# Gated delta-rule attention: residual in f16 passes, y normed ahead of its transposition, heads summed in PSUM

### What is the reference?

```python
qkv = x @ Wqkv; z = x @ Wz; a = x @ Wa; b = x @ Wb
q, k, v = split(silu(causal_conv4(qkv)))
g = -exp(A_log) * softplus(a + dt_bias); beta = sigmoid(b)
q = l2norm(q) * DK ** -0.5; k = l2norm(k)
def step(S, (q_t, k_t, v_t, g_t, b_t)):
    S = S * exp(g_t)
    S = S + k_t[:, None] * ((v_t - k_t @ S) * b_t)[None, :]
    return S, q_t @ S
y = scan(step) * silu(z)
y = y * rsqrt(mean(y * y, -1) + EPS) * norm_w
x = layernorm(x + y @ Wout)
```

### Which lines change?

The scalar that norms y is applied to y by GpSimd (new step YN) before the transposition, so the projection sums both heads in PSUM and VectorE adds one result of 512 columns per batch. A is kept as an f16 copy and an f16 rest, W0 as f16, and the residual is two f16 passes per head. The biases of the decays are added by GpSimd, so that one exponential of 768 columns takes the place of four; the f16 copy of A moves from ScalarE to GpSimd, and VectorE forms the rest. The order tables JOBS, CHAIN and LOADS are new throughout.

```diff
-         + [("W0", 0), ("AW", 0), ("CO", 0), ("X", 1), ("W0", 1), ("AW", 1), ("CO", 1), "O", "YT", "SS"])
-ALL = 130
+         + [("W0", 0), ("AW", 0), ("CO", 0), ("X", 1), ("W0", 1), ("AW", 1), ("CO", 1), "O", "SS", "YN", "YT"])
+ALL = 120
...
-    "K0": [("mask", "pool", 0), ("exp", "act", 1), ("product", "pe", 2), ("decay0", "dve", 2), ("decay1", "dve", 3)],
-    "K1": [("product", "pe", 0), ("decay", "dve", 1), ("diagonal", "pool", 1), ("float16", "act", 2)],
+    "K0": [("bias", "pool", 0), ("mask", "pool", 0), ("exp", "act", 1), ("product", "pe", 2), ("decay0", "dve", 2), ("decay1", "dve", 3)],
+    "K1": [("product", "pe", 0), ("decay", "dve", 1), ("diagonal", "pool", 1), ("float16", "pool", 2), ("rest", "dve", 2)],
     "V": [("transpose", "pe", 0), ("half", "act", 0), ("full", "act", 1)],
-    "O": [("project", "pe", 1), ("add0", "dve", 1), ("add1", "dve", 2)],
+    "O": [("project", "pe", 1), ("add", "dve", 1)],
...
+        Al_last = own("Al_last", [P, B, 2, P], f16)
+        Al = [(Rh[b][:, :, 1, :], Al_last[:, b, :, :]) for b in range(B)]
+        W_half = [AP1[b][:, 0, 0, :].bitcast(f16).rearrange("p (h t) -> p h t", h=2) for b in range(B)]
...
-                        masked_decays(t, i)
+                        (shifted_rows if name == "bias" else masked_rows)(t, i)
                     elif kind == "K1":
-                        unit_diagonal(t, r, m, i)
-
-                def masked_decays(b, i):
+                        (unit_diagonal if name == "diagonal" else half_copy)(t, r, m, i)
+
+                def shifted_rows(b, i):
                     s, n = b % 2, b // 2
                     if b == 0:
 
-                        if not first(i):
-                            for q in range(2):
-                                pool.wait_ge(e_done[q], i * 2)
-                        else:
+                        if first(i):
                             pool.wait_ge(G_done, 2)
-                            pool.wait_ge(masks_done, 1)
-                            pool.wait_ge(in_l, 16)
-                        apart(pool)
                         nc.gpsimd.tensor_copy(bcur[:, :, :], bias[:, :, ds(i * 2, 2)]).then_inc(bcur_done, 1)
+                    pool.wait_ge(bcur_done, i + 1)
                     pool.wait_ge(Gb_in, i * 32 + 32)
                     if not first(i) or n:
                         pool.wait_ge(e_done[s], i * 2 + n)
-                    Gv = Gb[:, :, b * S:(b + 1) * S]
-                    nc.gpsimd.tensor_tensor(gm[s][:, :, 0:S], Gv, M0[:, :].rearrange("p (o t) -> p o t", o=1)
-                                            .to_broadcast((P, 2, S)), ALU.add)
-                    nc.gpsimd.tensor_tensor(gm[s][:, :, S:], Gv[:, :, P:S], M1[:, :].rearrange("p (o t) -> p o t", o=1)
-                                            .to_broadcast((P, 2, P)), ALU.add).then_inc(gm_done[s], 1)
+                    apart(pool)
+                    for h in range(2):
+                        for c in range(2):
+                            to = gm[s][:, h, c * S:c * S + (S, P)[c]]
+                            last = nc.gpsimd.tensor_scalar(to, Gb[:, h, b * S + c * P:(b + 1) * S],
+                                                           bcur[:, 2 * b + c, h:h + 1], None, ALU.add)
+                    last.then_inc(shifted[s], 1)
+
+                def masked_rows(b, i):
+                    s, n = b % 2, b // 2
+                    if first(i):
+                        pool.wait_ge(masks_done, 1)
+                    pool.wait_ge(shifted[s], i * 2 + n + 1)
+                    for of, width, mask in ((0, S, M0), (S, P, M1)):
+                        rows = gm[s][:, :, of:of + width]
+                        last = nc.gpsimd.tensor_tensor(rows, rows, mask[:, :].rearrange("p (o t) -> p o t", o=1)
+                                                       .to_broadcast((P, 2, width)), ALU.add)
+                    last.then_inc(gm_done[s], 1)
+
+                def half_copy(b, r, m, i):
+                    pool.wait_ge(diag_done[b], i * 2 + 2)
+                    if not first(i):
+                        pool.wait_ge(pe_step[b], pe_at(("CO", 1), i - 1))
+                    apart(pool)
+                    nc.gpsimd.tensor_copy(Ah[b][:, :, 0, :], AP0[b][:, :, 0, 0:P]).then_inc(ah_done[b], 1)
+                    nc.gpsimd.tensor_copy(Ah[b][:, :, 1, :], AP1[b][:, :, 0, :]).then_inc(ah_done[b], 1)
 
...
+                    elif st == "YN":
+
+                        pool.wait_ge(pool_step[b], pool_at("SS", i))
+                        whole = y[b][:, :, :, :].rearrange("p a c t -> p (a c) t")
+                        nc.gpsimd.tensor_tensor(
+                            whole, whole, rs[b][:, :].rearrange("p (u o) -> p u o", o=1).to_broadcast((P, 4, P)),
+                            ALU.mult).then_inc(pool_step[b], 1)
...
-                    elif name == "float16":
-
-                        act.wait_ge(diag_done[t], i * 2 + 2)
-                        if not first(i):
-                            act.wait_ge(pe_step[t], pe_at(("CO", 1), i - 1))
-                            act.wait_ge(pool_step[t], pool_at("T0", i - 1))
-                        nc.scalar.copy(Ah[t][:, :, 0, :], AP0[t][:, :, 0, 0:P]).then_inc(ah_done[t], 1)
-                        nc.scalar.copy(Ah[t][:, :, 1, :], AP1[t][:, :, 0, :]).then_inc(ah_done[t], 1)
...
-                def decays(b, i, heads):
+                def decays(b, i):
                     s, n = b % 2, b // 2
                     ln_exp()
-                    if heads[0] == 0:
-                        act.wait_ge(bcur_done, i + 1)
-                        act.wait_ge(gm_done[s], i * 2 + n + 1)
-                        if n:
-                            act.wait_ge(diag_done[b - 2], i * 2 + 2)
-                        elif not first(i):
-                            act.wait_ge(diag_done[b + 2], i * 2)
-                    for h in heads:
-                        nc.scalar.activation(Ex[s][:, h, 0:S], gm[s][:, h, 0:S], ACT.Exp, bias=bcur[:, 2 * b, h:h + 1])
-                        last = nc.scalar.activation(Ex[s][:, h, S:], gm[s][:, h, S:], ACT.Exp,
-                                                    bias=bcur[:, 2 * b + 1, h:h + 1])
-                    if heads[-1] == 1:
-                        last.then_inc(e_done[s], 1)
+                    act.wait_ge(gm_done[s], i * 2 + n + 1)
+                    if n:
+                        act.wait_ge(diag_done[b - 2], i * 2 + 2)
+                    elif not first(i):
+                        act.wait_ge(diag_done[b + 2], i * 2)
+                    nc.scalar.activation(Ex[s][:, :, :], gm[s][:, :, :], ACT.Exp).then_inc(e_done[s], 1)
...
-                        nc.scalar.copy(W[b][:, :, st[1], :], PS[b][:, 0:2 * P].rearrange("p (h t) -> p h t", h=2)).then_inc(
+                        nc.scalar.copy(W_half[b], PS[b][:, 0:2 * P].rearrange("p (h t) -> p h t", h=2)).then_inc(
...
-                        h, at = int(name[3]), acc[:, 2 * t + hf, :]
-                        if h == 0:
-                            dve.wait_ge(pj_full[r], m + 1)
-                            dve.wait_ge(pool_step[t], pool_at("SS", i))
-                        else:
-                            dve.wait_ge(acc_chain[t], i * 2 + hf + 1)
-                        nc.vector.scalar_tensor_tensor(at, PJ[r][:, h * D:(h + 1) * D], rs[t][:, 2 * h + hf:2 * h + hf + 1],
-                                                       at, ALU.mult, ALU.add).then_inc(
-                            pj_free[r] if h else acc_chain[t], 1)
+                        dve.wait_ge(pj_full[r], m + 1)
+                        nc.vector.tensor_tensor(
+                            acc[:, 2 * t:2 * t + 2, :], PJ[r][:, :].rearrange("p (c d) -> p c d", c=2),
+                            acc[:, 2 * t:2 * t + 2, :], ALU.add).then_inc(pj_free[r], 1)
+                    elif name == "rest":
+
+
+                        dve.wait_ge(ah_done[t], i * 2 + 2)
+                        if not first(i):
+                            dve.wait_ge(pe_step[t], pe_at(("W0", 1), i - 1))
+                        nc.vector.tensor_tensor(Al[t][0], AP0[t][:, :, 0, 0:P], Ah[t][:, :, 0, :],
+                                                ALU.subtract)
+                        nc.vector.tensor_tensor(Al[t][1], AP1[t][:, :, 0, :], Ah[t][:, :, 1, :], ALU.subtract)
...
-                        for h in {"decay0": [0], "decay1": [1], "decay": [0, 1]}[name]:
+                        if name == "decay":
+
+                            both_heads = PJ[r][:, 0:2 * width].rearrange("p (o a t) -> p o a t", o=1, a=2)
+                            of_head = Ex[s][:, :, of:of + width].rearrange("p h (o t) -> p h o t", o=1)
+                            last = nc.vector.tensor_tensor(
+                                to[t][:, :, :, :], both_heads.to_broadcast((P, 2, 2, width)),
+                                of_head.to_broadcast((P, 2, 2, width)), ALU.mult)
+                        else:
+                            h = int(name[-1])
...
```

(83 more changed lines are left out.)

### Where does the old version spend its time?

One profiled execution on the slowest core, in us unless ns is written; L12 is line 12 of the kernel. 1 busy time (PEld: TensorE's weight loads), 2 busy tenths in 40 slices (PEclk: granted clock), 3 DMA queues, 4 the chain that ended last, 5 costly groups with the idle time before them and its releaser, 6 DMA issues. The chain is left out here.

```text
span 1290.4 us, 31886 instructions
## 1 busy us (share of the span) xinstructions
PE 1200.8 (93%) x10716; PEld 990.3 (77%) x10716; DVE 1034.7 (80%) x2237; ACT 966.1 (75%) x1799; POOL 698.3 (54%) x806
## 2 busy tenths in 40 slices
PE   3558999999999999999999999999999978989996
PEld 2236888888888888888888888888888866778886
DVE  6737898989999999999998989999998856553335
ACT  1459998999999999998999999999999623243332
POOL 3264756666566566565656666666665321035551
PEclk8779999999999999999999999999999988979999
DMA  3101102020101010110202020101010003011100
GB/s 97 45 1 59 50 2 67 2 65 16 49 16 49 16 49 16 49 34 31 65 0 65 0 65 15 50 16 49 16 49 9 3 9 82 1 49 50 49 0 33
DMA packets 52477, 44.87 MB, mean 35 GB/s; under 512 B 14256, under 2 KB 48048, under 8 KB 52432
## 3 DMA queue, kind: packets, MB, share of 16 engines
q1 hardware_dynamic: 51456, 44.20, 11.6%
q10 hardware_dynamic: 976, 0.10, 0.1%
HBM read 43.11 MB, written 1.18 MB: 34 GB/s over the span
## 5 line engine op out<-in xcount | busy, mean ns | idle before, releaser
L905 DVE SCALAR_TENSOR_TENSOR cv<-PJ,cw,cv 128x510 f32<-128x510 f32 (+2 forms) x384 | 284.2, 741 | 13.6 <-ACT cv L632 9.8
L718 ACT CAST both<-PS 128x512 f16<-128x512 f32 x320 | 185.6, 586 | 29.5 <-PE PS L1080 28.9
L922 DVE TENSOR_TENSOR Zn<-PS,lev 128x256 f16<-128x256 f32 x384 | 155.4, 419 | 33.3 <-PE PS L1069 31.8
L545 POOL TENSOR_TENSOR sq<-KQ 128x512 f32<-128x512 f32 x64 | 66.9, 1045 | 151.3 <-ACT ln L662 85.1
L885 DVE TENSOR_TENSOR AP<-PJ,Ex 128x512 f32<-128x512 f32 (+1 forms) x256 | 130.8, 549 | 15.4 <-PE PJ L1031 11.8
L1045 PE MATMUL PJ<-wO,yT 128*128 128x256 f32 x512 | 139.3, 397 | 0.0
L1080 PE MATMUL PS<-both,Zn 128*128 128x64 f16 x1536 | 129.7, 193 | 0.2 <-DVE Zn L922 0.2
L872 DVE SCALAR_TENSOR_TENSOR acc<-PJ,rs,acc 128x256 f32<-128x256 f32 x256 | 122.0, 478 | 4.5 <-PE PJ L1045 2.3
L1078 PE MATMUL PS<-Zn,both 128*128 128x64 f16 x1280 | 114.2, 193 | 7.2 <-POOL both L589 5.4
L1080 PEld LDWEIGHTS PS<-both,Zn 128*128 128x128 f16 x1536 | 100.9, 98 | 21.6 <-issue 13.7
L1069 PEld LDWEIGHTS PS<-both,Ah 128*128 128x128 f16 x1536 | 79.5, 98 | 47.4 <-issue 26.7
(11 more groups left out here) (198 smaller groups left out, 3586.7 us busy)
## 6 DMA issues: line engine op xcount, KB each, us to landing
Gb<-g_rows SPq DMA_DIRECT2D x32, 512.0 KB, 4.5
wA<-in_L_attn_Wqkv SPq DMA_DIRECT2D x64, 128.0 KB, 2.2
wZ<-in_L_attn_Wz SPq DMA_DIRECT2D x16, 256.0 KB, 2.7
wO<-in_L_attn_Wout SPq DMA_DIRECT2D x16, 256.0 KB, 2.7
wg<-in_L_ffn_Wg SPq DMA_DIRECT2D x8, 256.0 KB, 2.8
wu<-in_L_ffn_Wu SPq DMA_DIRECT2D x8, 256.0 KB, 3.1
wd<-in_L_ffn_Wd SPq DMA_DIRECT2D x8, 256.0 KB, 2.8
acc<-in_x SPq DMA_DIRECT2D x2, 512.0 KB, 4.7
```

The lines of the kernel that those rows point to most:

```text
L718: nc.scalar.copy(new_columns(both[b], st[1]), PS[b][:, :].rearrange("p (x b w) -> p x b w", x=2, w=1 << st[1])).then_inc(act_step[b], 1)
L905: nc.vector.scalar_tensor_tensor(cv[hf][:, :, s:S], src, cw[:, t, TAPS - 1 - s:TAPS - s], cv[hf][:, :, s:S], ALU.mult, ALU.add).then_inc(p ...
L922: nc.vector.tensor_tensor(parted(Zn[:, b, n - 1, :, :], n, 0), packed(PS[b][:, 0:4 * H], n), mask.to_broadcast((P, 4, H >> n, 1 << n)), AL ...
```

### What were the times without the change?

| what | value |
|---|---|
| time, median of 3 runs | 1289.19 us (1288.61 to 1290.12) |
| profiled execution, its own time | 1292.17 us |
| its span | 1290.4 us |
| mean granted TensorE clock | 0.97 of full |
| TensorE busy | 1200.8 us (93%) |
| VectorE busy | 1034.7 us (80%) |
| ScalarE busy | 966.1 us (75%) |
| GpSimd busy | 698.3 us (54%) |

### What was predicted before the run?

TensorE was taken to bound the kernel, busy 199.95 of 200 us: 1289 us, less 29 for the f16 residual, plus 4 for stalls behind GpSimd, gave 1264 us, range 1247 to 1286 us.

### What happened to the run time?

Change in run time: +6.1%.

The changed kernel took 1369.3 us (median of 4 runs, 1368.29 to 1369.97) against 1289.21 us before: ratio 1.061, 95% interval 1.0597 to 1.0623. It is 80 us slower; 1264 us was forecast.

What follows compares the result with a forecast made beforehand.

Steps and rivals of the forecast that it cites:

- TensorE sets the pace, and the f16 residual takes 26 to 33 us from it: TensorE, residual product A·W: two f16 passes replace f32, saving 0.20 to 0.26 us for each of 128 groups, say 29 us.
- GpSimd gains 3.6 us per batch, priced by 1042 ns for 512 columns: GpSimd: bias, f16 copies and scaling add 3.6 us per batch, 233 us over 64 batches; busy share 62% becomes nearly 90%.
- Some 4 us for stalls behind it: Stalls behind the busier GpSimd: some 4 us given back from the saving.
- The way to be slower: GpSimd late before transposition and T0, PSUM free late: TensorE waits 3 us in each of 16 rounds, 1308 us; slower 0.13.
- VectorE comes out about even: VectorE: drops 256 scaled additions (122 us), gains 64 additions (at most 61 us) and 128 subtractions (at most 61 us).

### Why was the prediction wrong?

**The main cause.** The kernel became 80 us slower mainly because adding the biases of the decays on GpSimd takes 3.3 us per batch, and in GpSimd's fixed order two batches' biases and masks form a block of 10.6 us that the next exponential and the next weights wait behind. With the biases back in the exponentials (four per batch again), and all else as changed, the kernel took 1301.7 us in place of 1369.3: 68 of the 80 us. With the same additions in a cheaper form (1.8 us per batch) it took 1323.4 us. That the additions cost the time is shown; that it is their standing in one block, rather than GpSimd's load as a whole, is read from the timeline. The new table gives the biases of batches 1 and 2 GpSimd's slots 0 and 1 and their masks slots 2 and 3; no run put each mask right behind its bias with the load as it was.

**TensorE sets the pace, and the f16 residual takes 26 to 33 us from it.** The first half was right for before (399.88 us busy of 400). The cost was right: a group fell from 0.44 to 0.50 us to 0.22 us. But the step from there to the kernel's time failed. In the changed kernel TensorE waits; and with the biases back on ScalarE it is busy 388.26 us of 400, so the 11.7 us in which it is idle, 1.8 us of each round of 60.78 us, are about what the residual saves (some 0.25 us x 8 groups = 2 us a round). The gain turned into waits.

**GpSimd gains 3.6 us per batch, priced by 1042 ns for 512 columns.** This term was mis-sized. The f16 copies (0.80 us) and the scaling (1.04 us) fit. The 768 columns of bias were put at 1.56 us and took 3.30: an addition of one scalar per partition took 1035 ns for 256 columns, where an addition of two tensors of 256 columns took 707 ns. GpSimd's busy time rose by 316 us, not 233. Most of it is the instruction's own price: at the start four of them took 3.04 us (from 66.44 us) while VectorE did nothing. A collision has the rest: the 45 additions of 256 columns that ran beside one of VectorE's new subtractions had a median of 1305 ns, all others took 915 to 951. The Trainium skill, GPSIMD Engine Reference, section Engine selection, calls one-input operations roughly line-rate. The f16 cast on GpSimd (400 ns for 256 columns) is near VectorE's cast of that width (336 ns); the addition of a scalar per partition is not near VectorE's operation with scalars per partition (408 ns for 256 columns, in the experts), and for it the measurement decides.

**"Some 4 us for stalls behind it", with GpSimd near 90%.** The share came out (89%), but by luck: GpSimd's work is 58.0 us a round (357.88 us of 400), which would be 96% of a round as long as before, and is 89% only because the round grew. The price of the stalls did not come out. Per round the block made TensorE wait 1.43 and 0.84 us and run its next projection at the lower clock, 0.86 us more from its first pair to its third alone. These 3.1 us are most of the 4.05 us by which a round was longer than with the biases on ScalarE (64.83 against 60.78). Over 16 rounds 4.05 us are 65 us, where 4 had been set down.

**The way to be slower.** The prediction did name a late GpSimd as the strongest rival, 1308 us, but at 13% and, for the rounds, at the wrong place: before the transposition of y and before T0, the first step of the inverse. With the scaling taken off the way to the transposition the kernel took 1367.0 us, so that was not what the rounds lost; there the masks and the low part of the weights were late. Behind the last round the named place does cost: TensorE waits 4.9 us for the scaled y.

**VectorE comes out about even.** About right in sum (1034.7 us before, 1025.1 after), with errors in opposite directions: the additions to `acc` took 681 ns, not 956, and the subtractions 465 to 565 ns, not 478. With the biases back on ScalarE the subtractions took 718 and 788 ns. Leaving them out there gave 7 us.

**What stays open.** With the biases back on ScalarE 13.5 us remain above before and 38 above the forecast. In the profiled executions that kernel is only 1.3 us behind the one before when the last round begins (bias copy at 962.8 against 961.5 us), but 10 us behind at the last addition of the attention (1070.4 against 1060.3 us). So it lost most of what it stands above before in the drain, the work left when no further round comes in, and the saving that was forecast went into TensorE's waits in the rounds, each below a microsecond. In its drain TensorE waits 4.9 us for the scaled y, as in the changed kernel; what makes up the rest of the 10 us stays open. The subtractions have some 7 us of the 38. Whether the new order is to blame was not settled: the runs meant for it carried a wait of their own, a copy that came late for T0.

### What carries over to other kernels?

When work moves to an engine that has time, price it by the same instruction form there, not by its columns: adding a scalar per partition cost GpSimd twice what the row of a two-tensor operation had suggested (3.3 against 1.56 us). In a kernel with a fixed order on each engine, look at the longest block on the new engine and at who stands behind it, and not at its busy share alone. A step that hides within the rounds can still cost in the drain. And what leaves the engine that sets the pace is only gained if its suppliers come earlier too.

### What did the runs show of the hardware?

- GpSimd's addition of a scalar per partition took 603 to 614 ns for 128 columns and 921 to 951 for 256 where VectorE did nothing beside it; the means in the rounds are 615 and 1035. Its addition of two tensors took 609 to 616 ns for 256 columns and 1039 for 512 under the same condition (three instructions in all), with means of 707 and 1083. So alone a scalar per partition cost some 2.5 ns for each further column (317 ns / 128), two tensors 1.7 (427 / 256).
- TensorE's granted clock: 1.00 in the full stretch of 20 us, 0.91 in the one with the two waits (1.43 and 0.84 us), and 0.66 from 671 to 676 us, right behind them. The mean of the rounds is 0.97, and 1.00 with the biases on ScalarE or in the cheaper form.
- The time of VectorE's subtraction of two SBUF operands, 256 columns, depends on what GpSimd does beside it; the same size with one operand in PSUM took 412 ns in the mean. In the kernel with the biases on ScalarE it took 409 to 426 ns with no GpSimd instruction beside it (46 of 128), and 862 ns in the median, 1504 at most, where the only ones beside it were GpSimd's two-tensor operations of 256 columns and more (47 of 128). In the changed kernel 89 of 128 ran beside the scalar addition alone and took 418 ns in the median; there it was GpSimd's addition that became longer (1305 ns in the median against 915 to 951). That is why the subtractions were slower, 718 to 788 ns in means against 465 to 565, when GpSimd had less to do. The Trainium skill, SBUF — State Buffer, section Who interferes with whom, says that a VectorE instruction with two SBUF inputs contends with a GpSimd instruction that reads SBUF. These numbers agree.
